# Separate rings for the scores and their exponentials, and output halves added by transfers, in an attention and feed-forward block

**Profile.** One profiled execution on the slowest core, in us unless ns is written; L12 is line 12 of the kernel. 1 busy time (PEld: TensorE's weight loads), 2 busy tenths in 40 slices (PEclk: granted clock), 3 DMA queues, 4 the chain that ended last, 5 costly groups with the idle time before them and its releaser, 6 DMA issues. The chain is left out here.

```text
span 1497.8 us, 64444 instructions
## 1 busy us (share of the span) xinstructions
PE 1384.6 (92%) x26885; PEld 920.2 (61%) x26885; DVE 1339.0 (89%) x1587; ACT 1028.7 (69%) x1683; POOL 512.1 (34%) x490
## 2 busy tenths in 40 slices
PE   6599999999999999999999999999999999884597
PEld 3256666666666666666666666666666665553476
DVE  8398999999999999999999999999999998997886
ACT  4477777777777777777777777777777777672353
POOL 4312232223222332233222322232223322457786
PEclk8799999999999999999999999999999999996798
DMA  6525554455554444455555544544444544520000
GB/s 198 152 59 128 132 128 123 119 125 123 123 124 119 115 117 115 108 120 133 130 126 131 128 123 119 124 123 124 123 120 113 119 113 105 128 59 1 0 28 28
DMA packets 138884, 165.84 MB, mean 111 GB/s; under 512 B 21696, under 2 KB 100736, under 8 KB 138832
## 3 DMA queue, kind: packets, MB, share of 16 engines
q1 hardware_dynamic: 136848, 160.21, 43.2%
q0 software_dynamic: 1840, 4.52, 1.2%
q10 hardware_dynamic: 144, 0.39, 0.1%
HBM read 9.85 MB, written 4.19 MB: 9 GB/s over the span
## 5 line engine op out<-in xcount | busy, mean ns | idle before, releaser
L715 ACT ACTIVATE scores<-scores,low 128x1024 f32<-128x1024 f32 x512 | 587.2, 1147 | 345.6 <-DVE low L774 340.9
L787 DVE STREAM_TRANSPOSE p_turned<-scores 128x2048 f32<-128x2048 f32 x256 | 589.8, 2304 | 0.0
L774 DVE CUSTOM_DVE_ANT_0 scores<-s_ps,strip 128x1024 f32<-128x1024 f32 x384 | 459.9, 1223 | 118.0 <-PE s_ps L895 68.1
L895 PE MATMUL s_ps<-k_set,q_set 32*64 32x512 f32 x8192 | 538.5, 602 | 28.1 <-DMA k_set<-stage 15.8
L914 PE MATMUL o_ps<-p_turned,v 32*64 32x256 f32 x16384 | 477.4, 376 | 6.3 <-ACT y_out L702 6.2
L914 PEld LDWEIGHTS o_ps<-p_turned,v 32*64 32x64 f32 x16384 | 420.8, 132 | 95.2 <-issue 52.4
L626 POOL TENSOR_TENSOR y_out<-y_out,row_inv 128x512 f32<-128x512 f32 x128 | 133.0, 1039 | 733.1 <-ACT y_out L702 733.1
L895 PEld LDWEIGHTS s_ps<-k_set,q_set 32*64 32x64 f32 x8192 | 193.2, 132 | 216.4 <-issue 138.5
L629 POOL TENSOR_TENSOR x_sb<-x_sb,y_out 128x512 f32<-128x512 f32 x128 | 163.8, 1279 | 10.2
L762 DVE TENSOR_REDUCE low<-scores 128x1 f32<-128x1024 f32 x128 | 155.7, 1216 | 1.4 <-ACT scores L743 1.4
L854 PEld LDWEIGHTS o_ps<-wout_gated,o_t 128*128 128x128 f32 x1024 | 123.2, 194 | 47.1 <-issue 40.3
(11 more groups left out here) (117 smaller groups left out, 719.6 us busy)
## 6 DMA issues: line engine op xcount, KB each, us to landing
q_set<-stage SPq DMA_DIRECT2D x512, 64.0 KB, 2.1
k_set<-stage SPq DMA_DIRECT2D x512, 64.0 KB, 2.0
v<-v_stage SPq DMA_DIRECT2D x64, 384.0 KB, 4.9
h_unit<-hT SPq DMA_DIRECT2D x32, 512.0 KB, 5.2
v<-v_stage SPq DMA_DIRECT2D x32, 512.0 KB, 3.4
v<-v_stage SPq DMA_DIRECT2D x64, 256.0 KB, 4.7
v<-v_stage SPq DMA_DIRECT2D x64, 128.0 KB, 4.5
x_sb<-x_in SPq DMA_DIRECT2D x4, 512.0 KB, 6.7
```

Of the source, the lines that this page charges most:

```text
L715: nc.scalar.activation(scores[:, r, :], scores[:, r, :], ACT.Exp, scale=scale, bias=low[:, r:r + 1], accum_out=row_sum[:, s:s + 1]).then_i ...
L774: nc.vector.tensor_tensor_reduce(out=scores[:, r, :], in0=s_ps[:, s % SLOTS, :], in1=strip[a][:, first:first + T], scale=-1.0, scalar=BIG, ...
L787: nc.vector.transpose(p_turned[:, run, i % QT:i % QT + 2, :].rearrange("p s k -> p (s k)"), scores[:, i % SCORE_RING:i % SCORE_RING + 2, : ...
L895: last = nc.tensor.matmul(s_ps[DH * side:DH * side + DH, t % SLOTS, half * HALF:(half + 1) * HALF], q_set[a][rows, dims, at:at + DH], k_se ...
```

**Timings so far.**

- time, median of 3 (us): 1499.71
- lowest, highest (us): 1498.91, 1518.72
- profiled execution: its time, its span (us): 1499.66, 1497.8
- PE (TensorE matmul) busy (us, share): 1384.6, 92%
- DVE (VectorE) busy: 1339.0, 89%
- ACT (ScalarE) busy: 1028.7, 69%
- POOL (GpSimd) busy: 512.1, 34%
- mean granted TensorE clock: 0.97 of full speed

**Reference program.**

```python
h = _layernorm(x) * (1 + ca) + sa
qkv = (h @ w_qkv.T).reshape(b, t, 64, 3, 16).transpose(3, 0, 4, 1, 2)
q, k, v = qkv[0], qkv[1], qkv[2]
scores = einsum('bhid,bhjd->bhij', q, k) * 64 ** -0.5 + rel_bias[j - i + t - 1]
attn = softmax(scores)
out = einsum('bhij,bhjd->bhid', attn, v)
x = x + ga * (out.transpose(0, 2, 1, 3).reshape(b, t, 1024) @ w_out.T)
...   # second layer norm, feed-forward net, residual
```

**Modification.**

`scores` becomes a ring of two tiles (the PSUM slots' number), and the exponentials go to a ring `weights` of four. The minimum of step s no longer waits for the transpose of step s - 4 but for the exponential of step s - 2; the wait for the transpose moves to the exponential. The copy of a run to `o_t` moves from the start of the next double step to the end of the last one of the run, between its two exponentials, and `o_t` and `wout_gated` have a buffer for each head of the pair. GpSimd issues two transfers for each run that add one half of the partitions to the other (for tiles 0 to 3 into the first half, 4 to 7 into the second). The projection contracts over 64 partitions, in two tiles of 64 rows, and is written half a unit later than before (`PIECES`), save in the last units, where it stays at its old place. The reciprocals of the row sums move from steps 2 and 10 to 6 and 14.

```diff
-PIECES = ((0, "v", 0, 0, 0), (0, "v", 1, 1, 0), (2, "y", 0, 2, -1), (2, "y", 1, 3, -1),
+PIECES = ((0, "v", 0, 0, 0), (0, "v", 1, 1, 0), (2, "y", 2, 2, -2), (2, "y", 3, 3, -2),
           (8, "q", 0, 0, 1), (8, "q", 1, 1, 1), (8, "k", 0, 2, 1),
-          (10, "k", 1, 0, 1), (10, "y", 2, 1, -1), (10, "y", 3, 3, -1))
+          (10, "k", 1, 0, 1), (10, "y", 0, 1, -1), (10, "y", 1, 3, -1))
+EARLY = {(2, "y", 2): ("y", 0, -1), (2, "y", 3): ("y", 1, -1), (10, "y", 0): ("y", 2, -1), (10, "y", 1): ("y", 3, -1)}
...
-INVERT_STEP = {2: 1, 10: 0}
+INVERT_STEP = {6: 1, 14: 0}
+INVERT_EARLY = {2: 1, 10: 0}
...
+def multiplied_behind(u, s):
+    if s == QT - 2 and not live(u, -1):
+        return None
+    return {QT - 2: 2 * u - 1, STEPS - 2: 2 * u, LAST_PV: 2 * u + 1}.get(s)
...
-        scores = sbuf("scores", [P, SCORE_RING, T])
+        scores = sbuf("scores", [P, SLOTS, T])
+        weights = sbuf("weights", [P, SCORE_RING, T])
...
+                def sum_outputs(run):
+                    pool.wait_ge(o_t_done, run + 1)
+                    outputs = o_t[run % 2]
+                    for half in range(2):
+                        own, other = (slice(DH * h, DH * h + DH) for h in (half, 1 - half))
+                        tiles = slice(half * GROUP, half * GROUP + GROUP)
+                        nc.gpsimd.dma_start(outputs[own, tiles, :], outputs[other, tiles, :],
+                                            accum_op=ALU.add).then_inc(o_summed[run % 2], 16)
...   # ScalarE: exponential, copy, o_t
-                    nc.scalar.activation(scores[:, r, :], scores[:, r, :], ACT.Exp, scale=scale,
+                    if live(u, s - SCORE_RING):
+                        act.wait_ge(turned, STEPS * u + s - SCORE_RING + (2 if s % 2 == 0 else 1))
+                    nc.scalar.activation(weights[:, r, :], scores[:, s % SLOTS, :], ACT.Exp, scale=scale,
                                          bias=low[:, r:r + 1], accum_out=row_sum[:, s:s + 1]).then_inc(exped, 1)
...
-                    run = output_at(u, s)
-                    if run is not None:
-                        act.wait_ge(pv_done, 8 * run + 8)
-                        nc.scalar.activation(o_t ..., o_ps ..., ACT.Copy).then_inc(o_t_done, 1)
                     if s < STEPS and copied_by_act(u, s + 1):
-                        if live(u, s + 1 - SCORE_RING):
-                            act.wait_ge(turned, g - SCORE_RING + 1)
+                        if live(u, s - 1):
+                            act.wait_ge(exped, STEPS * u + s)
...
                     if s < STEPS:
                         exponential(u, s)
                     for piece in pieces_at(u, s):
                         evict(*piece)
+                    run = multiplied_behind(u, s)
+                    if run is not None:
+                        act.wait_ge(pv_done, 8 * run + 8)
+                        nc.scalar.activation(o_t[0 if s == STEPS - 2 else 1] ..., o_ps ..., ACT.Copy).then_inc(o_t_done, 1)
                     if s < STEPS:
                         exponential(u, s + 1)
...   # VectorE: minimum
-                    if live(u, s - SCORE_RING):
-                        dve.wait_ge(turned, g - SCORE_RING + 1)
+                    if live(u, s - SLOTS):
+                        dve.wait_ge(exped, g - SLOTS + 1)
...   # TensorE: projection
-                        for k in range(GROUP):
-                            last = nc.tensor.matmul(o_ps[:, bank, k * D:(k + 1) * D], o_t[:, (i % 2) * GROUP + k, :],
-                                                    wout_gated[:, a * D:(a + 1) * D], start=True, stop=True)
+                def write_outputs(n, a, banks):
+                    pe.wait_ge(o_summed[a], 32 * n + 32)
+                    pe.wait_ge(wout_ready[a], n + 1)
+                    for k in range(GROUP):
+                        for half in range(2):
+                            own = slice(DH * half, DH * half + DH)
+                            last = nc.tensor.matmul(o_ps[:, banks[half], k * D:(k + 1) * D],
+                                                    o_t[a][own, half * GROUP + k, :], wout_gated[a][own, :],
+                                                    start=True, stop=True)
...
-    nc = bacc.Bacc("TRN2", target_bir_lowering=False, num_devices=1)
+    nc = bacc.Bacc("TRN2", target_bir_lowering=False, num_devices=1, dynamic_dma_scratch_size=8192)
```

More of the change, by code:

```diff
@@ L93, with pieces_of @@
 W_COLS = 2 * IC * D + I
-def pieces_at(u, s):
-    listed = [(t, what, i, bank, u + offset) for t, what, i, bank, offset in PIECES
-              if not isinstance(u, int) or 0 <= u + offset < UNITS]
+def pieces_of(u):
+    listed = []
+    for t, what, i, bank, offset in PIECES:
+        if isinstance(u, int) and u == LN2_UNIT and (t, what, i) == (10, "y", 0):
+            listed += [(10, "y", 2, 1, u - 1), (10, "y", 3, 3, u - 1)]
+        elif isinstance(u, int) and u > LN2_UNIT and (t, what, i) in EARLY:
+            what, i, offset = EARLY[t, what, i]
+            listed.append((t, what, i, bank, u + offset))
+        elif not (isinstance(u, int) and (not 0 <= u + offset < UNITS or u == LN2_UNIT and t == 10 and what == "y")):
+            listed.append((t, what, i, bank, u + offset))
+            if isinstance(u, int) and u == LN2_UNIT and (t, what, i) == (2, "y", 3):
+                listed += [(2, "y", 0, 0, u - 1), (2, "y", 1, 1, u - 1)]
@@ L101, in pieces_at @@
     if isinstance(u, int) and u == UNITS - 1:
         listed += [(t, what, i, bank, u) for t, what, i, bank in LAST_PIECES]
+    return listed
+def pieces_at(u, s):
     return [(what, i, bank, n, pieces_before(u) + place + 1)
-            for place, (t, what, i, bank, n) in enumerate(listed) if t == s]
+            for place, (t, what, i, bank, n) in enumerate(pieces_of(u)) if t == s]
 def pieces_before(u):
-    if isinstance(u, int) and u == 0:
-        return len(FIRST_PIECES)
-    none_yet = sum(1 for p in PIECES if p[4] < 0)
@@ L112, in pieces_before, with outputs_before, outputs_until @@
-    return len(FIRST_PIECES) - none_yet + len(PIECES) * u
+    if isinstance(u, int):
+        return len(FIRST_PIECES) + sum(len(pieces_of(n)) for n in range(u))
+    return len(PIECES) * u + (pieces_before(2) - len(PIECES) * 2)
+def outputs_before(u):
+    if isinstance(u, int):
+        return sum(1 for n in range(u) for p in pieces_of(n) if p[1] == "y")
+    return GROUPS * u + (outputs_before(2) - GROUPS * 2)
+def outputs_until(u, s):
+    return outputs_before(u) + sum(1 for p in pieces_of(u) if p[1] == "y" and p[0] <= s)
@@ L115, in written @@
 def written(u, what, i):
-    return pieces_before(u) + 1 + [p[1:3] for p in PIECES if p[4] >= 0 or u > 0].index((what, i))
+    return pieces_before(u) + 1 + [p[1:3] for p in pieces_of(u)].index((what, i))
 def units(engine, slot, drain):
-    for s in range(STEPS):
-        slot(0, s)
-    with engine.Fori(1, LN2_UNIT) as u:
+    for u in range(2):
+        for s in range(STEPS):
+            slot(u, s)
+    with engine.Fori(2, LN2_UNIT) as u:
         for s in range(STEPS):
@@ L488, in attention @@
         wout_pair = sbuf("wout_pair", [P, 2, D])
-        wout_gated = sbuf("wout_gated", [P, 2 * D])
+        wout_gated = [sbuf(f"wout_gated{a}", [P, D]) for a in range(2)]
         strip = [sbuf(f"strip{a}", [P, STRIP]) for a in range(2)]
-        scores = sbuf("scores", [P, SCORE_RING, T])
+        scores = sbuf("scores", [P, SLOTS, T])
+        weights = sbuf("weights", [P, SCORE_RING, T])
         low = sbuf("low", [P, SCORE_RING])
@@ L496, in attention @@
         p_turned = sbuf("p_turned", [P, 2, QT, T])
-        o_t = sbuf("o_t", [P, QT, QUADS * QUAD])
+        o_t = [sbuf(f"o_t{a}", [P, QT, QUADS * QUAD]) for a in range(2)]
         stage = sbuf("stage", [P, 2, T])
@@ L515, in attention @@
         wout_loaded = sem("wout_loaded")
-        wout_ready = sem("wout_ready")
+        wout_ready = [sem(f"wout_ready{a}") for a in range(2)]
         piece_written = sem("piece_written")
@@ L530, in attention @@
         o_t_done = sem("o_t_done")
+        o_summed = [sem(f"o_summed{a}") for a in range(2)]
         inverted = sem("inverted")
@@ L602, in load_strip, with gate_wout @@
                                           ).then_inc(strip_ready[a], 1)
-                def gate_wout(n):
+                def gate_wout(n, a):
                     hp, b = n // B, n % B
@@ L607, in gate_wout @@
                         if hp > 0:
-                            pool.wait_ge(wout_ready, n)
+                            pool.wait_ge(wout_ready[a], n)
                         for half in range(2):
[L610 to L616, removed]
+                            nc.gpsimd.dma_start(wout_pair[DH * half:DH * half + DH, a, :],
+                                                wout_t[:, 2 * hp + a, :]).then_inc(wout_loaded, 16)
+                        pool.wait_ge(wout_loaded, 32 * (2 * hp + a + 1))
+                    nc.gpsimd.tensor_tensor(wout_gated[a][:, :], wout_pair[:, a, :], gates[:, 0, b, :],
```

(77 more changed lines are left out.)

**After the run.** Slower: a run takes 5.8% more time than it did.

| | before | after |
|---|---|---|
| time, median of 4 (us) | 1499.68 | 1592.94 |
| lowest, highest (us) | 1498.91, 1518.72 | 1579.94, 1601.95 |
| profiled execution: its time, its span (us) | 1499.66, 1497.8 | 1587.35, 1585.2 |
| mean granted TensorE clock | 0.97 | 0.955 |

The ratio is 1.0583, with a 95% interval from 1.0466 to 1.07: the change makes the kernel slower.

What follows compares the result with a forecast made beforehand. In the attention VectorE and TensorE were taken to bound each other. A gain of 1.7 us a unit over 29 units, 49 us, against 4 us of waits in the last units and at the end, gave 1455 us, range 1430 to 1484.

Steps and rivals of the forecast that it cites:

- The step that failed: Sum by adding transfers: some steps wait in the last units and at the end, 4 us together; nothing counted elsewhere.
- The gap behind the transpose: VectorE's idle time before the minima, 2.9 us a unit: 60% should go, 1.7 us a unit, 49 us over 29 units.
- TensorE's saving: Projection on TensorE, 4.0 us a unit, should take half: 2.0 us gained, only a part reaching the late scores.
- The strongest way to the slower side: Copy to o_t delays exponential, minimum waits about 1 us twice a unit; transfers slow q, k loads: 1535 us; slower, chance 0.05.
- The end of the attention: Last units and end: the sum by transfer lies between copy to o_t and projection; some steps wait, 4 us together.

**Why the prediction was wrong.**

**The main cause.** I forecast 1455 us, 45 us faster, and 1592.94 us were measured, 93 us slower. The transfers that add the output halves cost more than all else gives: without them, with everything else of the change in place and the halves left unadded, the kernel took 1516.27 us, 77 us less; and put alone into the kernel before, where nobody used their results, they made 1499.41 us into 1562.10 us. Those of a unit's second run are issued when its multiplication ends, and that is the very moment at which v is spread for the next unit. v's 256 KB pieces landed 6.3 us after their issue and not 4.7 us, TensorE waited 37.3 us for v in 800 us where it had not waited at all, and 9.3 us for k, where it had waited 0.9 us. With the adding transfers of the second head held back until v had landed, the wait for v fell to 1.8 us, most units went from 40.8 us to between 39.0 and 40.2 us, and the kernel took 1557.74 us.

**The step that failed.** In the sum I counted the transfers only in the last units and at the end, with 4 us in all, and at nothing in the 29 units before, without a reason written down. The reason behind it was that their result is needed half a unit later there. That is true of their result and says nothing of what they displace: where the sum had 4 us, the runs showed 77 us. The DMA engines are busy for half of a unit of the kernel before, which looks like room. But in one unit of its trace the last piece of v is issued at 639.36 us, pieces of its size land after 4.5 us, and TensorE multiplies with v from 645.64 us on: a reserve of under 2 us. Between the profiled executions of the changed kernel and of the one without the transfers (its fastest, 17 us under its median) lie 88 us: 43 us in units 5 to 28, 16 us in units 1 to 4, 9 us in the last three, 5 us at the end, and 16 us in the feed-forward part, whose code they don't touch and whose time is another matter, told below. Of the 16 us in units 1 to 4, most lies in two units of 48.3 and 44.8 us, in which instructions were loaded again.

**The gap behind the transpose, mis-sized.** VectorE's 2.9 us of idle time a unit was to fall by 60%, by 1.7 us; no row gave that share. With the two rings alone it fell to 53.0 us in 20.5 units, 2.6 us, the minimum itself took 1204 ns for 1223 ns (0.2 us a unit), and a unit took 39.2 us for 39.8 us. The kernel took 1480.93 us for 1498.86 us: faster by 1.1%, well under half of what I took. The gap named VectorE's own transpose because that was the wait that ended last; the scores came just behind it, and the wait took their name when the other was gone.

**TensorE's saving, not seen in the time.** I counted on 2.0 us a unit of shorter projection, in part. It fell from 4.0 to 2.3 us, by 1.7 us, and the steady unit was 39.2 us with it (adding transfers left out) and 39.2 us without it (rings alone). With the shorter projection TensorE waited 14.4 us for ScalarE to take the projection out of PSUM and 6.5 us for VectorE's minima in 800 us. A projection that ends earlier is followed by scores that wait for the minima and by a multiplication that waits for the eviction. The two kernels differ in more than the projection, in the place of the copy to o_t above all, so a small gain that another order ate up isn't excluded.

**The strongest way to the slower side, half right.** I named 1535 us by the copy to o_t holding up an exponential, and by slower loads of q and k. The first didn't happen: without the transfers ScalarE stood 46.0 us in 800 us before that copy, but no minimum waited for an exponential in the rows, and the unit was no longer for it. The second was nearer: the adding transfers did slow other loads, but first of all those of v, which I hadn't named (37.3 us of waiting, against 9.3 us for k). I gave it a clause and a chance of 0.05.

**The end of the attention.** For the last units and the end I gave 4 us; it took 14.9 us more from the last transpose to the feed-forward part, and the last three units 13.1 us. Three things stand in one chain there: the transfers between the copy and the projection, and the copy to o_t on ScalarE and the transfers' wait on GpSimd, each ahead of a part of the second layer norm. With both orders put back the end took 41.9 us, without the transfers 39.4 us, before 29.4 us: taking away either leaves most of the loss. Taking away both wasn't tried, so how the 14.9 us divide stays open.

**The feed-forward part.** Its 16.6 us are a matter of phase. Of the eight profiled executions it took 134.8 us in the changed kernel, 132.1 us in the one with the transfers held back, and 117.4 to 119.2 us in the six others, three of which had the adding transfers. In the two kernels where it was longer the VectorE instruction that writes hid_q started just behind GpSimd's and took 1.4 to 1.8 us in the loop, in the steady loop of the others 0.42 us. So it isn't the transfers' direct doing, and what decides it in a given execution isn't settled; it may be a part of why the changed kernel's times spread over 22 us, but one execution of each kernel was profiled.

**What to carry to other kernels.**

A transfer whose result isn't needed for a long time still takes its bandwidth at the moment of its issue: look at which transfers are in flight then, when they land, and how long before their use, and not at the mean share of the DMA engines. Idle time that names one releaser is only free down to the next one; where two engines bound each other in lockstep, ask what would end the wait second before a gap is counted as gain. A new wait inserted in an engine's fixed order holds all that stands behind it, which cost nothing that showed in the steady part here; at the end, where nothing else was left to do, it stood in the chain.

**What the runs showed of the hardware.**

**A loop's instructions can be loaded again in the midst of its run.** In the kernel before, there is no load on the queue q8, which brings instructions, between 135 and 1200 us, while the loop over the units runs. In the changed kernel, nine come between 178 and 225 us, when the loop is on its second turn; the DMA queues in that stretch:

```profile
q1 hardware_dynamic: 3830, 4.71, 42.4%
q0 software_dynamic: 400, 0.72, 9.3%
q8 instruction: 9, 0.15, 1.5%
```

The two units that this stretch overlaps are the slowest ahead of the last three, 48.3 and 44.8 us. TensorE stood for most of the first 5 us below, and behind that its clock was at the lower of its two levels, 1.2 GHz, in part of both stretches (the first numbers of a row are its stretch and length, then come the busy times of TensorE, its weight loads, VectorE, ScalarE and GpSimd; the granted clock is the third number from the end):

```profile
180.00:185.00 5.00, 1.12 (x16) 0.65 (x24) 0.20 (x2) 1.56 (x3) 0.00 (x0) 0.76 0.39 70
185.00:190.00 5.00, 5.00 (x43) 2.91 (x30) 2.13 (x3) 0.69 (x1) 0.00 (x0) 0.56 0.44 92
```

In the kernel with the transfers held back nine loads came on the second turn too, and nine again from 582 to 628 us and nine from 1024 to 1072 us, with a stall of TensorE of 5.1 and of 4.8 us just at the head of the turn. The two kernels with other orders at the end had three such turns each, beside units of 46 to 50 us. None came behind the loop's first turn in the profiled executions of the kernel before, of the rings alone, of the kernel without adding transfers, and of the kernel before with spare transfers. So neither the transfers alone nor the rest of the change alone brought them; what does isn't known. The Trainium skill, page "Runtime: NRT & Kernel Launch", section "Instruction fetch mechanics", says that an engine's instruction memory is a FIFO refilled in blocks of 16 KiB, and that a branch to a block that isn't at hand makes the engine wait for its load. The size agrees (0.15 MB in nine loads); why nine blocks came again for one turn of a loop that otherwise ran without a load on this queue, no run here shows.

**An instruction of VectorE on SBUF can take four times as long beside GpSimd.** The instruction that writes hid_q took 0.42 us when it started 0.1 us ahead of GpSimd's and 1.83 us when it started 0.1 us behind, and a whole loop stayed in one order or the other, for 1.3 us in each turn. The Trainium skill, page "SBUF — State Buffer", section "SBUF: two separate sides", says that the two engines share a pair of ports by an exclusive lock that whoever starts first holds for the whole instruction, and that this holds, against a GpSimd instruction that reads SBUF, for VectorE's instructions with two inputs in SBUF; the rows agree, since hid_q is written from hid and hid_scale while GpSimd reads hid and hid_mag.

**Matmuls on two tiles of 64 rows side by side took 58% of the time** of as many on 128 rows: 2.32 against 4.01 us a unit for 32 of 128 columns each.
